# Decoder layer on one core: states, downs, final adds and the last terms of y change their places in a pass

### What does this kernel compute?

```python
# scan: dt, xc, B, C come from the normed x ("front")
h = exp(cumlogsumexp(...))           # h[t] = exp(dt*A)*h[t-1] + dt*B*xc, one scan per state
y = einsum('bts,btds->btd', C, h) + D_param * xc        # 16 terms, one per state
x = x + y
x = x + attention(layernorm(x), ctx)                    # 16 heads, done as 8 pairs
xt = layernorm(x)
y = einsum('eth,ehd->etd', silu(xt@w1) * (xt@w3), w2)   # "up" and "down", 13 tiles of 128 hidden rows
x = x + einsum('etd,te->td', y, combine) + shared
```

### Which lines change?

The slots of the states are redrawn. The state behind the layer norm of the experts is gone, a second one ahead of the first pair (`PRE_TOO`) is added, and the states of the tiles go from tiles 1 to 8 to tiles 0 to 7. log1p goes from pair 6 to pair 5, the series to pair 7, dt to tile 8. Downs follow four tiles behind instead of seven. The product of the last state with C is taken at tile 8, and GpSimd adds the last two terms of y in passes 0 to 2 (VectorE still does so for group 0, in `tail_rest`). The pass's final add moves into the next pass, behind its first state. Transposes of the tail are asked for at other places in TensorE's queue.

```diff
@@ -26,11 +26,12 @@
 EPS = 1e-5
 
 
-UNITS = [1, 1, 0, 1, 1, 1, 1, 1, 0, 1, 0, 1, 1, 1, 1, 1, 1, 1, 1, 0, 0, 0, 0]
-PRE, LN_SLOT, TILE0 = 0, HP + 1, HP + 2
-TAIL_Y, TAIL_LN = 9, 10
-
-FRONT = [["ln"], ["conv"], ["silu"], ["split"], ["abs"], [], ["log1p", "series"], ["dt"]]
+UNITS = [1, 1, 1, 0, 1, 1, 1, 0, 1, 1, 0, 1, 1, 1, 1, 1, 1, 1, 1, 0, 0, 0, 0, 0]
+PRE, PRE_TOO, PAIR0, LN_SLOT, TILE0 = 0, 1, 2, HP + 2, HP + 3
+TAIL_C, TAIL_Y, TAIL_LN = 8, 9, 10
+
+FRONT = [["ln"], ["conv"], ["silu"], ["split"], ["abs"], ["log1p"], [], ["series"]]
+DT_AT = 8
 FILL_FRONT = {1: "ln", 3: "conv", 5: "silu", 7: "split", 9: "abs", 11: "log1p", 12: "series", 13: "dt"}
 X3_EARLY = 1
 assert len(UNITS) == TILE0 + MT and sum(UNITS) == NS
@@ -95,9 +96,20 @@
 
 PREP2_AT = 7
 SLOTS = 3
-Y_N = NS - 3
-DOWN_LAG = 7
-QUERY_AT = (8, 10, 12)
+
+
+def y_n(g):
+
+    return NS - 1 if g else NS - 3
+
+
+def y_base(g):
+
+    return sum(y_n(i) for i in range(g))
+
+
+DOWN_LAG = 4
+QUERY_AT = (9, 11, 12)
 GATE_N = 29
 FFN_N = 2
 
@@ -493,12 +505,15 @@
             def unit(g, n):
 
                 last = n - 2
-                if 1 <= last <= Y_N:
+                if 1 <= last <= NS - 3:
                     pool.wait_ge(*s.at("unit", (g * NS + n - 1) * UNIT_N + 4))
-                    pool.wait_ge(*s.at("hc", g * NS + last + 1))
-                    pool.wait_ge(*s.at("y_add", g * Y_N + last - 1))
-                    nc.gpsimd.tensor_tensor(y[:, :, :], y[:, :, :], h[:, last % SLOTS],
-                                            ALU.add).then_inc(s["y_add"], 1)
+                    add_y(g, last)
+
+            def add_y(g, n):
+
+                pool.wait_ge(*s.at("hc", g * NS + n + 1))
+                pool.wait_ge(*s.at("y_add", y_base(g) + n - 1))
+                nc.gpsimd.tensor_tensor(y[:, :, :], y[:, :, :], h[:, n % SLOTS], ALU.add).then_inc(s["y_add"], 1)
 
             def norm(g, p):
                 n = g * HP + p
@@ -526,11 +541,13 @@
             def body(g, ahead, further):
                 for n in states(PRE, ahead):
                     unit(g + 1, n)
+                for n in states(PRE_TOO, ahead):
+                    unit(g + 1, n)
                 for p in range(HP):
                     norm(g, p)
                     if further and "ln" in FRONT[p]:
                         rstd(0, g + 2)
-                    for n in states(1 + p, ahead):
+                    for n in states(PAIR0 + p, ahead):
                         unit(g + 1, n)
                 rstd(2, g)
                 for n in states(LN_SLOT, ahead):
@@ -538,11 +555,15 @@
                 if ahead:
                     rope_keys(g + 1)
                 for m in range(MT):
+                    if ahead and m == TAIL_LN:
+                        rstd(1, g + 1)
                     ffn_tile(g, m)
                     for n in states(TILE0 + m, ahead):
                         unit(g + 1, n)
-                    if ahead and m == TAIL_LN:
-                        rstd(1, g + 1)
+                    if ahead and m == TAIL_C:
+                        pool.wait_ge(*s.at("unit", (g + 2) * NS * UNIT_N))
+                        add_y(g + 1, NS - 2)
+                        add_y(g + 1, NS - 1)
 
             for g in range(NG):
                 body(g, g + 1 < NG, g + 2 < NG)
@@ -741,6 +762,8 @@
             def body(g, ahead, further):
                 for n in states(PRE, ahead):
                     decay(g + 1, n)
+                for n in states(PRE_TOO, ahead):
+                    decay(g + 1, n)
                 for p in range(HP):
                     pair_qp(g, p)
                     if further and p == 1:
@@ -793,9 +816,10 @@
                         ffn_gate(g, m - 1)
                     for n in now:
                         decay(g + 1, n)
+                if ahead:
+                    tail_hq(g + 1)
                 ffn_gate(g, MT - 1)
                 if ahead:
-                    tail_hq(g + 1)
                     keys(g + 1)
 
             for g in range(NG):
@@ -938,7 +962,7 @@
                 steps.mark(V.tensor_scalar(v[:, :, :], v[:, :, :], LOG_FLOOR, None, ALU.max))
                 dve.wait_ge(*steps.at(3))
                 if n > SLOTS:
-                    dve.wait_ge(*s.at("y_add", g * Y_N + n - SLOTS))
+                    dve.wait_ge(*s.at("y_add", y_base(g) + n - SLOTS))
                 elif n == SLOTS:
                     dve.wait_ge(*s.at("hc", g * NS + 1))
                 steps.link(V.tensor_tensor_scan(h[:, n % SLOTS].rearrange("p k t -> p (k t)"),
@@ -948,16 +972,18 @@
 
             tail_s = Steps(dve, s, "tail", TAIL_N)
 
+            def tail_rest(g):
+                rest, last = h[:, (NS - 2) % SLOTS], h[:, (NS - 1) % SLOTS]
+                dve.wait_ge(*s.at("hc", (g + 1) * NS))
+                V.tensor_tensor(last, last, rest, ALU.add).then_inc(s["y_tail"], 1)
+                dve.wait_ge(*s.at("y_tail", 1))
+                dve.wait_ge(*s.at("y_add", y_base(g + 1)))
+                V.tensor_tensor(y[:, :, :], y[:, :, :], last, ALU.add).then_inc(s["y_tail"], 1)
+                dve.wait_ge(*s.at("y_tail", 2))
+
             def tail_y(g):
                 tail_s.start(g)
-                times_c(g, NS - 1)
-                dve.wait_ge(*s.at("hc", (g + 1) * NS))
-                rest, last = h[:, (NS - 2) % SLOTS], h[:, (NS - 1) % SLOTS]
-                V.tensor_tensor(last, last, rest, ALU.add).then_inc(s["y_tail"], 1)
-                dve.wait_ge(*s.at("y_tail", 2 * g + 1))
-                dve.wait_ge(*s.at("y_add", (g + 1) * Y_N))
-                V.tensor_tensor(y[:, :, :], y[:, :, :], last, ALU.add).then_inc(s["y_tail"], 1)
-                dve.wait_ge(*s.at("y_tail", 2 * g + 2))
+                dve.wait_ge(*s.at("y_add", y_base(g + 1)))
                 for k in range(KD):
                     tail_s.mark(V.scalar_tensor_tensor(out=yt[:, k, :], in0=xc[g % 2][:, k, :],
                                                        scalar=d_par[:, k:k + 1], in1=y[:, k, :],
@@ -1100,14 +1126,27 @@
             dve.wait_ge(*s.at("gate_split", 1))
             V.tensor_tensor(gate_lo[:, :, :], gate_w[:, :, :], gate_hi[:, :, :].bitcast(f32),
                             ALU.subtract).then_inc(s["gate_split"], 1)
+            times_c(0, NS - 1)
+            tail_rest(0)
             tail_y(0)
             tail_ln(0)
             hq_lo(0)
 
+            def final_add(g):
+
+                dve.wait_ge(*s.at("pe_w2", (g + 1) * MT))
+                for j, b in enumerate(w2_ps):
+                    V.tensor_tensor(x2[:, 2 * j:2 * j + 2, :], x2[:, 2 * j:2 * j + 2, :],
+                                    b[:, :].rearrange("p (t d) -> p t d", t=2), ALU.add).then_inc(s["x2_ready"], 1)
+
             def body(g, ahead, further):
                 for n in states(PRE, ahead):
                     unit(g + 1, n)
+                if g:
+                    final_add(g - 1)
                 products(g, 0)
+                for n in states(PRE_TOO, ahead):
+                    unit(g + 1, n)
                 for p in range(HP):
                     softmax_max(g, p)
                     if p + 1 < HP:
@@ -1136,19 +1175,20 @@
                         ffn_tile(g, m)
                     for n in states(TILE0 + m, ahead):
                         unit(g + 1, n)
+                    if further and m == DT_AT:
+                        front["dt"](g + 2)
+                    if ahead and m == TAIL_C:
+                        times_c(g + 1, NS - 1)
                     if ahead and m == TAIL_Y:
                         tail_y(g + 1)
                     if ahead and m == TAIL_LN:
                         tail_ln(g + 1)
                 if ahead:
                     hq_lo(g + 1)
-                dve.wait_ge(*s.at("pe_w2", (g + 1) * MT))
-                for j, b in enumerate(w2_ps):
-                    V.tensor_tensor(x2[:, 2 * j:2 * j + 2, :], x2[:, 2 * j:2 * j + 2, :],
-                                    b[:, :].rearrange("p (t d) -> p t d", t=2), ALU.add).then_inc(s["x2_ready"], 1)
 
             for g in range(NG):
                 body(g, g + 1 < NG, g + 2 < NG)
+            final_add(NG - 1)
 
         @block.tensor
         def _(pe):
@@ -1510,9 +1550,11 @@
                 for n in states(PRE, ahead):
                     send(g + 1, n)
                 query(g, 0)
+                for n in states(PRE_TOO, ahead):
+                    send(g + 1, n)
                 for p in range(HP):
                     latent_query(g, p)
-                    for n in states(p, ahead)[1:] if p else ():
+                    for n in states(PAIR0 + p - 1, ahead)[1:] if p else ():
                         send(g + 1, n)
                     if further and p == 1:
                         front_x1t(g + 2, 0)
@@ -1529,7 +1571,7 @@
                         weights_t(g, p - 1)
                     if p + 1 < HP:
                         query(g, p + 1)
-                    for n in states(1 + p, ahead)[:1]:
+                    for n in states(PAIR0 + p, ahead)[:1]:
```

(12 more changed lines are left out.)

### Where does the old version spend its time?

How to read it: one execution, slowest core, us unless ns; L and a number is a source line. 1 busy time by engine, 2 the same in 40 slices (tenths; PEclk the granted TensorE clock), 3 DMA queues, 4 the chain that set the end, 5 groups by cost and what they waited for, 6 DMA issues and landing times.

```text
span 1167.9 us, 11872 instructions
## 1 busy us (share of the span) xinstructions
PE 879.9 (75%) x4144; PEld 603.2 (52%) x4144; DVE 836.1 (72%) x1103; ACT 368.4 (32%) x1039; POOL 314.1 (27%) x184
## 2 busy tenths in 40 slices
PE   2277446789856688789956687799966679899798
PEld 1144135455555356445645355455763457466676
DVE  4898997698968993598967994479679963342531
ACT  1465522244522321234521331235403311243121
POOL 4013321012222671012213772012235730101031
PEclk9699555899977788899977898899978989999899
DMA  8057701111101223311101222221002304211151
GB/s 269 27 216 270 260 1 28 55 54 46 36 1 54 86 72 103 105 55 45 37 1 37 80 90 77 92 80 50 33 16 81 91 30 149 81 46 37 36 168 53
DMA packets 43994, 91.98 MB, mean 79 GB/s; under 512 B 8032, under 2 KB 19552, under 8 KB 43328
## 3 DMA queue, kind: packets, MB, share of 16 engines
q1 hardware_dynamic: 43936, 91.23, 23.8%
HBM read 76.02 MB, written 15.20 MB: 78 GB/s over the span
## 4 chain that ended last, share of the span: by engine, by line
DVE 44%; PE 36%; issue 8%; ACT 4%; POOL 2%; DMA 0%; SPq 0%; DVEq 0%; ACTq 0%; POOLq 0%
PE bank L1162 13%; DVE h L944 10%; PE bank L1283 7%; PE bank L1408 6%; DVE v L929 5%; DVE region L1005 3%; DVE da L936 3%; DVE v L938 3%; DVE h L921 2%; PE bank L1296 2%; DVE region L1032 2%; PE bank L1332 2%; PE bank L1321 2%; DVE region L1033 2%; PE bank L1387 1%
## 5 line engine op out<-in xcount | busy, mean ns | idle before, releaser
L1162 PE MATMUL bank<-x_hi,w_hl 128*128 128x512 f32 x752 | 279.4, 431 | 42.4 <-DVE region L1032 42.4
L1162 PEld LDWEIGHTS bank<-x_hi,w_hl 128*128 128x128 f32 x752 | 150.0, 200 | 90.8 <-issue 59.2
L514 POOL TENSOR_TENSOR region<-region 128x512 f32<-128x512 f32 x52 | 105.4, 2026 | 201.8 <-ACT region L555 201.8
L1283 PE MATMUL bank<-region,n_mat 128*64 128x512 f32 x512 | 125.9, 637 | 38.0 <-DVE region L1005 37.9
L1162 PE MATMUL bank<-x_lo,w_hl 128*128 128x512 f32 x376 | 154.1, 410 | 0.0
L500 POOL TENSOR_TENSOR y<-y,h 128x1024 f32<-128x1024 f32 x52 | 129.9, 2499 | 82.4 <-DVE h L944 82.4
L508 POOL TENSOR_TENSOR region<-region,sm_s 128x512 f32<-128x512 f32 x32 | 39.2, 1226 | 417.8 <-DVE sm_s L1023 417.8
L944 DVE TENSOR_TENSOR_SCAN h<-da,v 128x1024 f32<-128x1024 f32 x64 | 146.7, 2292 | 2.2
L555 ACT ACTIVATE region<-bank 128x512 f32<-128x512 f32 x116 | 69.3, 597 | 224.7 <-PE bank L1283 141.2
L1005 DVE TENSOR_TENSOR region<-bank,rope_q 128x1024 f32<-128x1024 f32 x96 | 115.2, 1221 | 23.9 <-PE bank L1162 19.5
L631 ACT ACTIVATE region<-bank,sm_s 128x64 f32<-128x64 f32 x256 | 76.2, 323 | 90.7 <-DVE sm_s L1017 90.7
(11 more groups left out here) (170 smaller groups left out, 1300.6 us busy)
## 6 DMA issues: line engine op xcount, KB each, us to landing
w_hl<-w_split SPq DMA_DIRECT2D x52, 512.0 KB, 4.0
w_hl<-w_split SPq DMA_DIRECT2D x32, 768.0 KB, 4.3
w<-in_w SPq DMA_DIRECT2D x52, 128.0 KB, 2.1
w_split<-w_hl SPq DMA_DIRECT2D x8, 768.0 KB, 3.7
x<-in_w SPq DMA_DIRECT2D x13, 256.0 KB, 5.5
x_raw<-in_x SPq DMA_DIRECT2D x4, 512.0 KB, 4.8
region<-in_wq SPq DMA_DIRECT2D x1, 2048.0 KB, 11.1
w_split<-x_hi SPq DMA_DIRECT2D x4, 512.0 KB, 4.8
```

Of the source, the lines that this page charges most:

```text
L514: nc.gpsimd.tensor_tensor(act_h[:, m, :], th_f[:, m % 2, :], gw[:, m % 2, :], ALU.mult).then_inc(s["pool_act"], 1)
L1162: last = mm(b, l, r, start=i_ == 0, stop=i_ == len(pairs) - 1)
L1283: last = mm(r2[hd * DC:(hd + 1) * DC, :], n_mat[:, p, c, blk, :], prod[:, tile, c, :], start=i_ == 0, stop=i_ == len(todo) - 1)
```

### How fast was the old version?

| | before |
|---|---|
| median of 3 runs | 1170.85 us (1169.83 to 1172.92) |
| profiled execution | 1169.78 us, span 1167.9 us |
| TensorE busy (PE) | 879.9 us, 75% |
| VectorE busy (DVE) | 836.1 us, 72% |
| ScalarE busy (ACT) | 368.4 us, 32% |
| GpSimd busy (POOL) | 314.1 us, 27% |
| mean granted TensorE clock | 0.876 of full speed |
| chain that ended last | DVE 44%, PE 36%, issue 8%, ACT 4% |

### Faster or slower?

Change in run time: -3.4%.

The changed kernel takes 1131.38 us (1130.76 to 1132.67), beside 1171.88 us for the kernel before (median of four runs, 1169.83 to 1173.87): a ratio of 0.9656 [0.9635, 0.9677]. The profiled execution took 1131.56 us with a span of 1129.7 us. VectorE is busy for 844.5 us (836.1 before), TensorE for 868.4 us (879.9), GpSimd for 324.7 us (314.1); the mean granted clock is 0.887 (0.876).

The account below looks back on a forecast made before the run. VectorE, not TensorE, was taken to be on the chain in three places of passes 0 to 2. Savings of 14, 15 and 21 us less 4 made 46, taken as 43: 1128 us, between 1109 and 1145.

Parts of the forecast that it names:

- The seventh pair: Seventh pair of passes 0 and 1: log1p sent ahead, series behind, one state left; about 7 us each, 14 us saved.
- The layer norm: State holding back the second x_lo moves to VectorE's idle wait behind the first products; about 5 us a pass, 15 us.
- The seam: Pass end: two y adds leave VectorE, three downs fewer; overlapping savings of about 7 us a pass, 21 us.
- TensorE's clock: It may fall in new gaps; with possible trouble from GpSimd's adds, the reason to take 43 us off, not 46.
- The final add behind the first state: Final adds now stand between first state and products: 1.3 us more a pass, 4 us back.
- the 3 us held back: Sum of 46 us taken as 43, for GpSimd's adds slowing VectorE or holding tile 9's product, and TensorE's clock falling.
- The strongest way to a slower kernel: GpSimd's adds stall the seam, late final adds hold the latent query, TensorE absorbs other gains: about 1182 us; slower 0.03.

### Why the forecast hit the total and missed the seam

The measured outcome, 40 us less, comes in the main from two stretches where VectorE alone kept the pass waiting and the change took work out of its line: the seventh of the eight head pairs in passes 0 and 1, and the layer norm ahead of the experts in passes 0 to 2. With the pairs' old slots put back the changed kernel took 1145.65 us instead of 1131.38, and with a state put back behind the layer norm 1146.97. A third part, downs (the second product of an expert tile) four tiles behind instead of seven, is worth 16.5 us by itself (1147.84 us with it undone). Most of that was eaten in the same stretch, the seam from the last tiles of a pass to the first pair of the next, by two other parts of the change: dt at tile 8 and GpSimd's adds of the last two terms of y.

- The seventh pair: forecast 7 us in each of two passes, for taking log1p and the series out of VectorE's line ahead of the next row maximum, with which a pair's softmax begins. Right in kind, and somewhat more: from its row maximum to the next, pass 1 went from 21.8 us to 11.8 us. The pair behind it lost 1.7 us, because the series and a state now last until the first add of x2. Undoing the slots cost 14.3 us, beside the 14 us forecast.
- The layer norm: forecast 5 us in each of three passes for moving a state from there to the wait behind the first products. Right: from the first add of x2 to the second x_lo (the low part of the normed rows, which the experts wait for) it went from 21.1 us to 16.9, 16.8 and 16.1 us. Put back, the state cost 15.6 us in all, and taking it from behind the first products made the pairs no shorter: they took 124.9 us with and without it in pass 0.
- The seam: forecast 7 us in each of three passes, from three downs fewer at the end and from two adds less on VectorE. This step failed: from the last scan to the transposed keys it gave 0.3, -0.6 and 4.4 us. The downs were sized rightly: with the old lag the seam grew by 5.9, 5.6 and 4.8 us. What was wrong was to count the adds as a gain once they left VectorE, and to take dt at tile 8 as free; 3 us for all troubles of that kind was far too little.
- dt: at tile 8 it stands in VectorE's line ahead of the product with C and of tile 9, and TensorE waited 7.5 us there in pass 0. Moved behind the last x_lo, where VectorE idles, it gave 10.5 us back (1120.89 us).
- GpSimd's adds: they run one after the other, behind its product of tile 8, and VectorE, which had the time, waits 5.3 us for them in a pass without dt. With dt moved and VectorE adding again the kernel took 1109.45 us, 11.4 us less. With dt still at tile 8 the same change gave passes 0 and 1 nothing (seams of 41.1 and 40.4 us against 40.6 and 41.2). There the first add ran beside dt, and TensorE, which had waited 7.5 us behind dt, waited only 0.3 us more for y.
- TensorE's clock: the forecast counted a fall in new gaps among the troubles worth 3 us. In the seam of pass 1 of the changed kernel TensorE waits 7.45 us from 672.99, and from 675.6 to 685.8 its granted clock is 0.50, the lower of its two levels. With dt moved it is there for 3.4 us (678.0 to 681.4), and with VectorE adding as well not at all. So 5.2 of the 11.8 us that this last change took from the three seams are not a shorter wait but the same products at a granted clock of 1.00 instead of 0.95, 0.95 and 0.91.
- The final add behind the first state: forecast 1.3 us more in each pass. From the transposed keys to the end of the first products it went from 10.6 us to 11.8 us behind passes 0 and 1, and stayed at 6.4 us behind pass 2, whose successor carries no state. So the size was right, for two passes and not three; this was read from the traces, and no kernel was run without it.

With both troubles out of the way the seams are 33.0, 32.9 and 32.6 us, 7.7 to 9.4 us under those of the kernel before, which is near what had been forecast for the seam. It is not made up as the forecast had it: the downs are 5 to 6 us of it, and how the rest divides between the clock and parts that no run undid alone (the product with C a tile earlier, the places of the transposes and of the loads of the query's weights) is not shown.

So the total, 1128 us forecast and 1131 us measured, came out close by luck. It hides an error of 17 us in the seam (21 us forecast, 4.2 us found), made up in part by the 3.8 us that the tiles gave unforeseen, for which no cause was shown, by 6 us more at the pairs (16.0 us found, 14 less 4 for the final adds forecast) and by the 3 us held back. The strongest way to a slower kernel that the forecast named had GpSimd's adds stall the seam and TensorE, 94% busy through the pairs, absorb the other gains. The adds were a real cost, 11 us once nothing hid it, but did not turn the sum. TensorE was as busy as that only in pass 2 (76.1 of 81.1 us from the first row maximum to the eighth); in pass 1 of the kernel before it was busy for 72.5 of 81.2 us up to the seventh row maximum and for 24.3 of the 35.7 us behind it, so the gain of the seventh pair was not absorbed.

dt was also slower at its new place. In pass 1 its four operations take 3.14, 2.20, 3.25 and 1.22 us; in the kernel before, behind the last pair, they took 1.17, 1.95, 1.22 and 1.23 us. VectorE and GpSimd in the seam of pass 1 of the changed kernel (timeline):

```profile
668.21 2.38 POOL L516 TENSOR_TENSOR y<-y,h 128x1024 f32<-128x1024 f32 x1
668.53 3.14 DVE L934 SCALAR_TENSOR_TENSOR fb<-fa,fb 128x1024 f32<-128x1024 f32 x1
...
671.70 2.20 DVE L935 TENSOR_TENSOR fb<-fb,u 128x1024 f32<-128x1024 f32 x1
...
672.78 3.32 POOL L516 TENSOR_TENSOR y<-y,h 128x1024 f32<-128x1024 f32 x1
673.93 3.25 DVE L936 SCALAR_TENSOR_TENSOR dt<-dt,fb 128x1024 f32<-128x1024 f32 x1
677.21 1.22 DVE L937 TENSOR_TENSOR u<-dt,xc 128x1024 f32<-128x1024 f32 x1
```

The first operation ends at 671.67, 1.08 us after GpSimd's add ended at 670.59, and the third at 677.18, 1.08 us after the add that ended at 676.10; the fourth, alone, takes 1.22 us. Each ran about as if it began when GpSimd had finished. The Trainium skill, in "SBUF — State Buffer", section "Who interferes with whom", states that a VectorE instruction with two inputs in SBUF contends with a GpSimd instruction that reads SBUF, and that the ports the two share are an exclusive lock, so that the order of issue decides who blocks; the trace agrees, as both adds had begun before the operations that they held back. With VectorE adding the last two terms the third operation took 1.22 us, as GpSimd had no add beside it.

### What carries over to other kernels?

Look for the stretches where one engine's line is on the chain although that engine waits elsewhere in the pass, and move that line's work to such a wait: here three such moves (the series and log1p, the state of the layer norm, three downs) were worth 14.3, 15.6 and 16.5 us. Work that leaves a busy engine is a gain only if the engine that takes it ends earlier; follow who waits for the last piece, and what stands ahead of it in the new queue. Where two parts of a change act on the same stretch, test them apart and together: putting GpSimd's adds back on VectorE changed a seam by less than 1 us while dt stood in front, and shortened it by about 4 us when dt did not. And look at the granted clock of a stretch before a gain there is put down to the wait alone: nearly half of those 4 us were the same TensorE work at a higher clock.

### What did the runs show of the hardware?

An operation of VectorE on two numbers a partition can take longer than one on 1,024 when GpSimd is at work. In the kernel before, in the layer norm of pass 1, GpSimd's add runs from 613.24 for 2.36 us, and VectorE's product of 128x2 numbers beside it takes 2.31 us; the same line took 0.16 us at 607.36 with GpSimd idle (timeline):

```profile
607.36 0.16 DVE L832 TENSOR_TENSOR ln_s<-ln_s 128x2 f32<-128x2 f32 x1 [0.82 <-POOL ln_s L473]
...
613.24 2.36 POOL L500 TENSOR_TENSOR y<-y,h 128x1024 f32<-128x1024 f32 x1
613.31 2.31 DVE L832 TENSOR_TENSOR ln_s<-ln_s 128x2 f32<-128x2 f32 x1 [0.22 <-POOL ln_s L473]
```

VectorE's adds of 1,024 numbers a partition show the same. In the kernel before, beside GpSimd's add and its product of a tile, the last two took 1.90 and 2.21 us. With VectorE's adds and dt at tile 8 they took 1.22 us each behind tile 9 of pass 0, where GpSimd was idle.
